# Parameter chain from GpSimd to VectorE, a third table slot, kernel values ahead of states in every group

## What was changed

The constants, and the weights of the first projection, are loaded earlier in the queue of transfers. Variances of x come in five segments of rows instead of four pairs, and the rows are shared out anew (ScalarE five rows and a part of one, GpSimd two and the last chunks, VectorE part of one). The 34 last steps of the parameter chain (weights, scaling and carries) leave GpSimd for VectorE. A third table slot lies in a part of `big` that held x. In each group PE makes the kernel values behind the first transpose, ScalarE takes their upper half behind the first evacuation, and VectorE does the recurrence, then tables of g+2, phases of g+3, and only then the lower half of the kernel values and the scaling of g+1; the sines run one group further ahead.

```diff
-    ACT_ROWS, POOL_ROWS, DVE_ROWS = (0, 1, 2, 4, 6), (3, 5), (7,)
+    SEGMENTS = (slice(0, 1), slice(1, 2), slice(2, 4), slice(4, 6), slice(6, 8))
+    SEGMENT_OF = (0, 1, 2, 2, 3, 3, 4, 4)
+    ACT_PARTS, POOL_PARTS, DVE_PARTS = 6, 3, 1
...
+        tabs = [tab[:, 0], tab[:, 1], big[:, 6 * row:7 * row].rearrange("p (k q t) -> p k q t", k=2, q=GQ)]
...
-        EARLY, LATE = 28, 51
+        EARLY, LATE, WEIGHTS_AT, SCALING_AT, CARRIES_AT = 28, 17, 14, 24, 34
...
+            sp.dma_start(sh["const"][:], io["const"][:, 0:P]).then_inc(const_in, 16)
...
+                if b == 0:
+                    sp.dma_start(b_raw[:], io["b"].rearrange("(k p) -> p k", p=P),
+                                 allow_slow_non_contiguous=True).then_inc(small_in, 16)
+                    sp.dma_start(wp_raw[:], io["W"].rearrange("(k p) d -> p k d", p=P)).then_inc(w_in, 16)
+                    sp.dma_start(b1_raw[:], io["b1"].rearrange("e (k p) -> (e k) p", p=P)).then_inc(w_in, 16)
...
-            def complex_product(out_re, out_im, a, b):
-
-                do(tt(prod[:], pairs[:, a].unsqueeze(2).broadcast_to([P, 2, 2, Q]),
-                      pairs[:, b].unsqueeze(1).broadcast_to([P, 2, 2, Q]), ALU.mult))
-                do(tt(out_re, prod[:, 0, 0], prod[:, 1, 1], ALU.subtract))
-                do(tt(out_im, prod[:, 0, 1], prod[:, 1, 0], ALU.add))
-
             def reciprocal_root(r):
 
-                pair = slice(2 * r, 2 * r + 2)
+                pair = SEGMENTS[r]
                 pool.wait_ge(var_ready, r + 1)
                 ts(nmr[:, pair], small[:, 0, pair], -0.5, None, ALU.mult).then_inc(rstd_ready, 1)
-                tt(rstd[:, pair], small[:, 3, pair], minus_half[:], ALU.pow).then_inc(rstd_ready, 1)
+                tt(rstd[:, pair], small[:, 3, pair], minus_half[:, 0:pair.stop - pair.start], ALU.pow).then_inc(rstd_ready, 1)
...
             def kernel_weights(g):
+                if g == 0:
+                    pool.wait_ge(late_done, WEIGHTS_AT)
                 if g >= 2:
...
+            assert steps[0] == LATE, steps[0]
             reciprocal_root(0)
-            pool.wait_ge(inverse_done, 1)
-            do(ts(inv, inv, 2.0 * K_SCALE, None, ALU.mult))
-            do(ts(pairs[:, A_, 0], ea, -1.0, None, ALU.mult))
-            do(ts(pairs[:, A_, 1], pairs[:, A_, 1], -1.0, None, ALU.mult))
-            complex_product(pairs[:, P_, 0], pairs[:, P_, 1], N_, A_)
-            for k in range(2):
-                do(tt(pairs[:, P_, k], pairs[:, P_, k], inv, ALU.mult))
-            complex_product(pairs[:, Y_, 0], pairs[:, Y_, 1], C_, P_)
-            complex_product(cw[:, 0], cw[:, 1], Y_, E_)
-            for k in range(2):
-                do(ts(pairs[:, Y_, k], cw[:, k], 1.0, None, ALU.mult))
+            reciprocal_root(1)
             magnitudes(0)
-            reciprocal_root(1)
-            complex_product(pairs[:, N_, 0], pairs[:, N_, 1], Y_, E_)
-            complex_product(dd[:, 0, :, 0], dd[:, 0, :, 1], N_, W_)
-            do(ts(dd[:, 1, :, 0], dd[:, 0, :, 1], 1.0, None, ALU.mult))
-            do(ts(dd[:, 1, :, 1], dd[:, 0, :, 0], -1.0, None, ALU.mult))
-            complex_product(pairs[:, P_, 0], pairs[:, P_, 1], E_, E_)
-            complex_product(pairs[:, Y_, 0], pairs[:, Y_, 1], P_, X_)
-            do(tt(step[:, 0, :, 0], pairs[:, Y_, 0], powers[:, 7], ALU.mult))
-            do(tt(step[:, 1, :, 0], pairs[:, Y_, 1], powers[:, 7], ALU.mult))
-            do(ts(step[:, 1, :, 1], step[:, 0, :, 0], 1.0, None, ALU.mult))
-            do(ts(step[:, 0, :, 1], step[:, 1, :, 0], -1.0, None, ALU.mult))
-            assert steps[0] == LATE, steps[0]
-            kernel_weights(0)
-            normalise(tiles_of((3,), SOON))
             reciprocal_root(2)
-            normalise(tiles_of((5,), SOON))
+            normalise([(3, c) for c in range(3)])
             reciprocal_root(3)
+            normalise([(3, c) for c in range(3, C - 1)])
+            reciprocal_root(4)
+            normalise([(5, c) for c in SOON])
             for b in range(B):
                 normalise([(b, C - 1)])
+            kernel_weights(0)
+            magnitudes(1)
             kernel_weights(1)
-            magnitudes(1)
             for g in range(2, G):
+                magnitudes(g)
                 kernel_weights(g)
-                magnitudes(g)
...
+            act.wait_ge(small_in, 16)
+            act.activation(b_cols[:], b_raw[:].unsqueeze(2).broadcast_to([P, KD, P]), ACT.Copy).then_inc(spread_b, 1)
...
             trigonometry(0)
-            normalise(0)
-            normalise(1)
-            act.wait_ge(small_in, 16)
-            act.activation(b_cols[:], b_raw[:].unsqueeze(2).broadcast_to([P, KD, P]), ACT.Copy).then_inc(spread_b, 1)
-            normalise(2)
-            normalise(4)
             act.wait_ge(w_turned, 1)
             act.activation(sh["wp"][:, 0], ps_w, ACT.Copy, scale=W_SCALE).then_inc(w_hi, 1)
             act.activation(sh["bias"][:], ps_bias, ACT.Copy)
             act.activation(sh["b1"][:], ps_b1, ACT.Copy).then_inc(out_of_w, 1)
-            normalise(6)
+            for b in (0, 1, 2, 4, 6):
+                normalise(b, SOON)
+            normalise(7, range(4, C - 1))
             for g in range(-1, G + 1):
                 if there(g - 1):
                     gelu(g - 1)
                 for i in range(ROUNDS):
                     if there(g + 1):
                         evacuate(g + 1, i)
-                if there(g + 1):
-                    upper_k(g + 1)
+                    if there(g + 1) and i == 0:
+                        upper_k(g + 1)
                 if there(g + 1):
                     upper_x(g + 1)
-                if there(g + 2):
-                    trigonometry(g + 2)
+                if g == -1:
+                    trigonometry(1)
+                    trigonometry(2)
+                if g >= 0 and there(g + 3):
+                    trigonometry(g + 3)
...
             for g in range(-1, G):
                 if there(g + 1):
                     turn(g + 1, 0)
+                    kernel_values(g + 1)
                     for i in range(ROUNDS):
                         if i < ROUNDS - 1:
                             turn(g + 1, i + 1)
                         states(g + 1, i)
-                    kernel_values(g + 1)
                 if there(g):
                     within(g)
...
-                pair = slice(2 * r, 2 * r + 2)
+                pair = SEGMENTS[r]
                 st = [stats[:, pair, :, k] for k in range(6)]
                 sm = [small[:, k, pair] for k in range(4)]
-                dve.wait_ge(stat_done, 2 * C * (r + 1))
+                dve.wait_ge(stat_done, C * pair.stop)
...
-                if g >= 2:
-                    dve.wait_ge(y_ready, J * (g - 1))
+                if g >= 3:
+                    dve.wait_ge(y_ready, J * (g - 2))
+                if g == 2:
+                    dve.wait_ge(norm_act, ACT_PARTS)
+                    dve.wait_ge(norm_pool, POOL_PARTS + B)
                 dve.wait_ge(mag_step, MAG_STEPS * g + MAG_STEPS)
                 for k in range(2):
                     dve.wait_ge(trig_step, TRIG_STEPS * g + (5, 3)[k])
-                    tt(tab[:, g % 2, k], trig[:, k], mag[:, g % 2], ALU.mult).then_inc(tab_done, 1)
+                    tt(tabs[g % 3][:, k], trig[:, k], mag[:, g % 2], ALU.mult).then_inc(tab_done, 1)
...
+            def do_late(ins):
+
+                late_steps[0] += 1
+                ins.then_inc(late_done, 1)
+                dve.wait_ge(late_done, late_steps[0])
+
+            def complex_product(out_re, out_im, a, b):
+
+                do_late(tt(prod[:], pairs[:, a].unsqueeze(2).broadcast_to([P, 2, 2, Q]),
+                      pairs[:, b].unsqueeze(1).broadcast_to([P, 2, 2, Q]), ALU.mult))
+                do_late(tt(out_re, prod[:, 0, 0], prod[:, 1, 1], ALU.subtract))
+                do_late(tt(out_im, prod[:, 0, 1], prod[:, 1, 0], ALU.add))
...
             statistics(0)
+            variance(0)
+            statistics(1)
+            variance(1)
             dve.wait_ge(late, 6)
             dve.reciprocal(w[:, 5], w[:, 9]).then_inc(inverse_done, 1)
-            statistics(1)
-            variance(0)
             for r in range(1, B // 2):
                 statistics(2 * r)
                 statistics(2 * r + 1)
-                variance(r)
+                variance(r + 1)
             tables(0)
-            for b in DVE_ROWS:
-                normalise(b)
-            phases(1)
             dve.wait_ge(w_hi, 1)
             stt(out=sh["wp"][:, 1], in0=ps_w, scalar=W_SCALE, in1=sh["wp"][:, 0], op0=ALU.mult,
                 op1=ALU.subtract).then_inc(out_of_w, 1)
+            normalise(7, range(4))
+            dve.wait_ge(late, LATE)
+            dve.wait_ge(inverse_done, 1)
+            A_, C_, E_, N_, W_, P_, X_, Y_ = range(8)
+            inv = w[:, 5]
+            do_late(ts(inv, inv, 2.0 * K_SCALE, None, ALU.mult))
```

(89 more changed lines are left out.)

## The computation

```python
# first layer, on x = layernorm(input)
dtA = A * dt                                   # A = -exp(log_A_real) + i*A_imag, 256 x 32
Cc  = (C_real + 1j*C_imag) * (exp(dtA) - 1) / A
K   = 2 * einsum('dn,dnl->dl', Cc, exp(dtA[:, :, None] * t)).real   # one kernel per channel
y   = causal_convolution(x, K)                 # by FFT in the reference
x1  = input + layernorm(gelu(y) @ W.T + b)
# second layer: eight experts, each on its own 1024 tokens
h   = gelu(einsum('etd,edf->etf', tokens(x1), w1) + b1)
out = x1 + layernorm(einsum('etf,efd->etd', h, w2) + b2)
```

## Baseline

| | before |
|---|---|
| time, median of 3 (us) | 679.42 |
| profiled execution: its time (us) | 678.11 |
| profiled execution: span (us) | 676.3 |
| PE busy | 539.0 us (80%) |
| VectorE (DVE) busy | 509.6 us (75%) |
| ScalarE (ACT) busy | 402.3 us (59%) |
| GpSimd (POOL) busy | 169.7 us (25%) |
| mean granted PE clock | 0.903 |

### Profiler output for the unedited kernel

The page is one execution under the profiler, slowest core; times in us unless marked ns, Lnnn a source line. Parts: engine busy times, 40 slices in busy tenths (PEclk is TensorE's granted clock), DMA queues, the critical chain, the costliest instruction groups (busy, mean ns, idle before and its releaser), DMA issues.

```text
span 676.3 us, 15345 instructions
## 1 busy us (share of the span) xinstructions
PE 539.0 (80%) x6162; PEld 406.5 (60%) x6162; DVE 509.6 (75%) x1181; ACT 402.3 (59%) x660; POOL 169.7 (25%) x265
## 2 busy tenths in 40 slices
PE   0030447777787655999999999999999999999993
PEld 0020336666676542667777777777777777776673
DVE  4960599899888276887888888888888888888453
ACT  2542436667663135757767767767767767667642
POOL 1889912222200013102122122122122122122000
PEclk9965666888888787999999999999999999999998
DMA  7900044444444264112222223222312322100001
GB/s 236 316 1 0 1 127 127 128 128 127 126 108 118 52 218 147 40 63 84 74 71 97 91 71 100 89 71 77 111 71 90 98 71 92 66 9 32 32 32 62
DMA packets 71927, 61.79 MB, mean 91 GB/s; under 512 B 1905, under 2 KB 69681, under 8 KB 71857
## 3 DMA queue, kind: packets, MB, share of 16 engines
q1 hardware_dynamic: 71856, 60.83, 29.4%
HBM read 52.17 MB, written 8.65 MB: 90 GB/s over the span
## 4 chain that ended last, share of the span: by engine, by line
PE 57%; DVE 5%; ACT 1%; POOL 1%; issue 1%; ACTq 0%; POOLq 0%
PE ps_f L1020 24%; PE ps_a L1003 23%; PE ps_z L982 6%; PE ps_yT L971 2%; PE ps_hT L992 2%; POOL rstd_c L847 1%; DVE xres L1118 1%; DVE w L1141 1%; DVE stats_c L1122 1%; DVE zproj L1084 0%; DVE yT L1080 0%; DVE stats_c L1088 0%; DVE a L1137 0%; ACT a L898 0%; ACT a L901 0%
## 5 line engine op out<-in xcount | busy, mean ns | idle before, releaser
L1003 PE MATMUL ps_a<-hT,w 128*128 128x512 f16 x768 | 188.7, 383 | 4.5 <-ACT a L901 3.0
L1020 PE MATMUL ps_f<-w,a 128*128 128x256 f16 x1536 | 187.3, 273 | 0.0
L1020 PEld LDWEIGHTS ps_f<-w,a 128*128 128x128 f16 x1536 | 151.3, 98 | 28.2
L898 ACT ACTIVATE a<-ps_a,b_now 128x512 f16<-128x512 f32 x128 | 87.9, 687 | 119.6 <-PE ps_a L1003 119.5
L847 POOL TENSOR_TENSOR rstd_c<-var,minus_half_c 128x4 f32<-128x4 f32 x48 | 63.0, 1313 | 347.6 <-DVE var L1076 347.6
L1137 DVE TENSOR_TENSOR a<-a 128x512 f16<-128x512 f32 x128 | 87.0, 688 | 76.2 <-ACT a L901 75.2
L1003 PEld LDWEIGHTS ps_a<-hT,w 128*128 128x128 f16 x768 | 75.4, 99 | 70.9 <-ACT a L901 3.4
L420 PE MATMUL psT<-constants,tab 128*128 128x128 f32 x128 | 33.8, 415 | 67.9 <-ACT tin L351 34.6
L901 ACT ACTIVATE a<-ps_a,b_now 128x512 f32<-128x512 f32 x128 | 87.2, 681 | 0.7 <-DVE a L1137 0.7
L420 PEld LDWEIGHTS psT<-constants,tab 128*128 128x128 f32 x128 | 21.9, 209 | 74.8 <-ACT tin L351 38.0
L982 PE MATMUL ps_z<-wp,yT 128*128 128x256 f16 x384 | 49.0, 279 | 7.7 <-DVE zproj L1084 4.2
(11 more groups left out here) (163 smaller groups left out, 816.7 us busy)
## 6 DMA issues: line engine op xcount, KB each, us to landing
big<-kpad SPq DMA_DIRECT2D x8, 2048.0 KB, 10.0
w_raw<-in_L_ffn_w_dram SPq DMA_DIRECT2D x16, 1024.0 KB, 5.2
big<-in_L_attn_x_dram SPq DMA_DIRECT2D x8, 1024.0 KB, 12.1
xin<-in_L_attn_x_dram SPq DMA_DIRECT2D x16, 512.0 KB, 5.0
out_dram<-ff SPq DMA_DIRECT2D x16, 512.0 KB, 2.9
b<-in_L_ffn_b_dram SPq DMA_DIRECT2D x8, 128.0 KB, 4.7
kpad<-ksb SPq DMA_DIRECT2D x32, 4.0 KB
local<-in_const_dram SPq DMA_DIRECT2D x1, 290.0 KB, 3.0
```

The lines of the kernel that those rows point to most:

```text
L898: act.activation(a16[:, k % 2, 0, f], ps_a[:, f % A_BANKS], ACT.Gelu_apprx_tanh, scale=1.0 / W_SCALE, bias=b)
L1003: last = pe.matmul(ps_a[:, f % A_BANKS], w1[:, k // 2, wk, h, f * P:(f + 1) * P], hT[:, k % 2, xk, h].rearrange("p t n -> p (t n)"), start ...
L1020: last = pe.matmul(ps_f[:, r, t], a16[:, k % 2, ak, f, tokens], w2[:, k // 2, wk, f], start=(t == 0 and f == 0 and n == 0), stop=(t == 1 a ...
```

## On the chip

Change in run time: -2.4%.

| | before | after |
|---|---|---|
| time, median (us) | 679.53 (4 runs) | 663.33 (4 runs) |
| ratio, 95% interval | | 0.976, 0.973 to 0.979 |
| profiled execution: time, span (us) | 678.11, 676.3 | 662.78, 661.0 |
| start of the first recurrence (us) | 94.35 | 81.94 |
| first to eighth recurrence (us) | 122.09 | 115.20 |

The change is faster by 16.2 us, not by 24. The stretches of the two profiled executions add up: -12.4, -6.9, +2.4, +1.7 and -0.1 give -15.3, the difference of the spans.

A forecast was written before the change was run, and what follows sets the result against it. The prediction took GpSimd as the bound until the first state matmul and VectorE as nearly the bound in the groups. 679.4 - 17 - 7.8 = 654.6; it predicted 655 us, range 649 to 662.

The forecast's parts named there:

- The main cause: Until the first state matmul GpSimd is the bound; about 18 us of its work moves into VectorE's idle 26.2 us.
- the price of the chain on VectorE: Ahead of the first group, 34 short operations of 0.2 to 0.45 us cost VectorE about 10 us, within its idle time.
- 17 us for the prologue: Ahead of the groups: PE resumes at about 61 instead of 76.22 us, first recurrence near 77 instead of 94.35: minus 17.
- forecast sum of 24.8 us: Whole kernel: minus 17 us before the first recurrence and minus 7.8 us in the groups, from 679.4 to 654.6 us.
- VectorE's wait of 7.8 us for the kernel values: In the groups, first to eighth recurrence: VectorE's wait for the upper half of the kernel values should vanish, minus 7.8 us.
- Both reasons that the forecast gave: In the groups: kernel values ahead of states, and a third table slot letting transposes go on without the table; together minus 7.8 us.
- The way to a slower kernel: In the groups: trigonometry waiting for phases closes a serial loop through ScalarE, PE and VectorE; kernel about 740 us; slower 0.03.

## Review

### Why the kernel became faster by 16 us and not by the 24 forecast

**The main cause, forecast rightly: GpSimd was the bound ahead of the first group, and handing the 34 late steps of its parameter chain to VectorE shortens the path.** Before, VectorE idled 26.2 us for the last normalisation scales, which GpSimd made late. With the 34 steps put back on GpSimd and everything else of the change kept, the kernel took 674.23 us instead of 663.33, and the first recurrence started at 94.26 us, as before the change (94.35). With only the part ahead of the groups (the prologue) changed it took 666.36 us, with only the groups changed 673.36, against 678.58 for the kernel before on the same chip.

**The step that failed: the price of the chain on VectorE.** The forecast took 0.2 to 0.45 us for each step, about 10 us for all 34, which is what such steps take when VectorE works alone. It put the first recurrence near 77 us and gave 17 us for the prologue; measured were 81.94 us and 12.4. The forecast had GpSimd normalise its last tiles, until about 60 us, in just that time, and still priced the two engines as if they were independent. From 53.55 to 72.02 us the 34 steps and the phases between them took 18.5 us, the steps alone 15.8, with single `128x64` steps at 0.54, 0.64 and 1.06 us beside others of 0.20. With GpSimd's 15 tiles left out and its next magnitudes held until the chain was done, the same instructions took 11.8 us, the steps alone 10.0, each `128x64` step 0.19 to 0.24 us and each product 0.42 or 0.43; the first recurrence came at 74.58 us and the kernel took 655.89 us. VectorE had no pause in this stretch, so its slowed work, the steps and its own four tiles of x ahead of them (3.70 us instead of 1.61), is what the time came from.

Not all of these 7.4 us were to be had in the kernel as changed, for leaving the tiles out also brought GpSimd's first kernel weights forward, from 61.39 to 56.38 us. With the tiles in place PE went on at 62.45 us, as forecast (61), and ended the first group's states at 69.83, while VectorE began the second half of their scaling at 73.95. An estimate from these rows: an undisturbed VectorE would have brought the first recurrence forward by about 4 us, to about 78. That is most of what the prologue lacked, 12.4 us instead of 17. Of the forecast sum of 24.8 us the profiled spans show 15.3: the prologue lacks 4.6 us, the groups 0.9, and the two stretches behind them, for which the forecast had nothing, cost 2.4 and 1.7 us.

The Trainium skill states a mechanism for it ("SBUF — State Buffer", section "Who interferes with whom"): VectorE and GpSimd share a port pair; a VectorE instruction with two SBUF inputs, or in a two-port mode, contends with a GpSimd instruction that reads SBUF, and one with at most one SBUF input outside these modes doesn't. The traces agree: in the groups of the kernel after the multiplication that reads states from PSUM took 1.08 us each time, beside GpSimd's magnitudes too, while the pair of sums behind it, both inputs in SBUF, took 0.69 us alone and 1.81 beside them.

**The groups: right in mechanism, smaller in size.** The forecast was that VectorE's wait of 7.8 us for the kernel values would vanish. It did: no such wait is left. From the first to the eighth recurrence 6.9 us were gained (122.09 to 115.20). The shortfall is longer work: VectorE was busy for 110.3 us there instead of 108.9. The sums of the recurrence took 25.4 us instead of 24.5 and the pair sums 14.2 instead of 13.3, the latter slow where they fall beside GpSimd's magnitudes; no run took this apart. Both reasons that the forecast gave have a share. With the kernel values put back behind the states, and the third slot and VectorE's new order kept, the wait stayed away in the first five intervals and returned ahead of the last two groups (2.4 and 3.2 us), and first to eighth recurrence took 119.4 us: the place of the kernel values is worth 4.2 of the 6.9 us, or 2.9 by the end of the last gelu. The whole kernel took 664.65 us then, which is hardly apart from 663.33.

**The tail was left out.** From the start of the eighth recurrence to the end of the last gelu the kernel now takes 19.85 us instead of 17.46. The last Toeplitz transfer (the kernel values read back as a matrix) used to start 2.9 us behind its kernel values (210.57 to 213.42 us), and now starts 4.8 us behind them (191.29 to 196.09): there is one Toeplitz buffer, and the matmuls of the group before that read it (`within`) end at 195.54 us. That is 1.9 of the 2.4 us. The trace shows this order; no run took it apart, but every kernel with the whole new order of the groups needed 19.6 to 20.4 us there, and the one with the prologue alone 17.9.

**What stays open.** In the profiled execution the opening of the feed-forward layer took 26.9 us instead of 25.2, with a granted clock of 0.69 instead of 0.78. Five further kernels with the change or a part of it took 25.1 to 25.5 us there, at 0.78 to 0.79, which speaks for this one execution and against the change as the cause; why the clock was lower was not settled.

**The way to a slower kernel did not occur.** The feared loop, in which sines wait for phases issued behind the recurrence, would have made a group 31 us long. ScalarE does wait for the phases, 20.7 us in six waits, but a steady group takes 17.6 us. That states running one group ahead keep the loop open fits this, and no run took it away.

### What to carry to other kernels

Work moved from GpSimd into VectorE's idle time is not free if GpSimd goes on working beside it: ask for each stretch what GpSimd does then, and whether both operate from SBUF; here a chain that takes 10.0 us with GpSimd nearly silent took 15.8. A wait in the middle of a pipeline can have two remedies, a slot that lets the producer run ahead and an earlier place in the producer's own queue; here the slot, with the consumer's new order, was enough in the steady groups, and the place counted in the last two, where the consumer has less other work. Test the two apart before crediting one. When a pipeline's groups get shorter, look at its last groups: a single buffer that had slack can become the bound there.

### What the runs showed of the hardware that was not expected

- VectorE's `128x64` operations of the chain, with all operands in SBUF, took 0.19 to 0.24 us with GpSimd nearly silent, and up to 1.06 us beside its multiplications of the magnitudes; the same instructions were busy 10.6 us in one case and 17.2 us in the other. GpSimd's operations were longer too: its seven magnitude steps took 3.55 us in the groups before the change and 4.50 us after it.
- GpSimd's power operation grows with its columns: 1.67 us for `128x8` and 2.93 us for `128x16`. The five finer segments cost 13.0 us of it (two of eight columns, three of 16, the last of which took 3.83 us) against 11.7 for four pairs.
